# A gather stage with one engine fetching, in place of three: index columns copied by GpSimd

## The chip, the cores and the metric

The kernel runs on one NeuronCore of a Trainium2 chip. The metric is the device time of one execution in microseconds (us), the median of the runs shown. In this text PE is TensorE, DVE is VectorE, ACT is ScalarE, POOL is GpSimd and SP is SyncE; ACTq, SPq and POOLq are the instructions that such an engine's own sequencer executes (register work, waits, DMA issues).

## The reference

The model is two graph layers in one. A layer norm and a two-step graph convolution come first; the second half is an edge network, and it is the part that the change touches:

```python
h = relu(layernorm(x))                                   # 6250 nodes x 128
w = silu(edge_attr @ We1 + be1) @ We2 + be2              # 200000 edges, 64 -> 128 -> 128
m = w * (h[src] @ Wlin)                                  # a row of a node table for each edge
agg = segment_sum(m, dst, 6250)                          # edges are sorted by dst
x = x + h + silu(agg @ Wn1 + bn1) @ Wn2 + bn2
```

`h @ Wlin` is computed once for each node and stored in device memory as `lin_table`, 6272 rows of 128 fp32. For each of the 200000 edges one row of 512 bytes is then fetched by the index `src`.

## The kernel before

The edges are cut into tiles of 128 and groups of 8 tiles (U = 8), 196 groups in all. Four groups make a turn (RING = 4), 49 turns (ITERS), and each group of a turn has its own slot `s` of the buffers. The first turn and the last are written out, the 47 between are a loop. The last turn has 27 tiles, as the edges end there.

For one group the five engines do this:

- GpSimd (`gather`, L542; `gather_turn`, L583) issues one indirect DMA for each tile. It reads 128 indices from one column of `idx[:, s, :]` and brings 128 rows of `lin_table` into `gat[:, s, j, :]`. Before a group it waits for the indices (`lin.idx_ready`, L585 and L586) and for the slot to be free (`msg_ready`, L586 and L587).
- ScalarE (`edge_act`, L783) copies the transposed edge attributes out of PSUM (L786) and applies two SiLUs (L791). It then waits until the gathers of a group have landed and copies the 8 index columns of the group four further on from `idx_all` (`after_gather`, L672; `next_idx`, L665 and L666).
- TensorE turns the edge attributes (`turn_ea`), multiplies by We1 (`layer1`, L1543) and We2 (`layer2`, L1554), and sums messages with one-hot matrices (`group_sums`, L1571).
- VectorE forms the messages from the gathered rows (`messages`, L1185, products at L1208), makes the one-hot matrices (L1212) and adds the sums to `agg` (L1225).
- SyncE loads the edge attributes (`load_ea`).

In each of the 47 loop turns one tile, the last of the fourth group (`ASIDE`), isn't gathered by GpSimd. Its 128 rows are fetched one at a time by plain DMAs of 512 bytes: 72 by SyncE and 56 by ScalarE (`fetch_rows`, L382, issues at L390, with the row numbers loaded into registers at L386). SyncE issues 18 and ScalarE 14 of them in every group. VectorE takes this tile from a buffer of its own (L1202 and L1204). Nothing plans the order: each engine's instructions run as they are written, and semaphores tie the engines together.

Of the kernel before, what the change touches and what calls it, by code (L numbers as in the profile page):

```python
# [14 lines left out]
P = 128  # L15
# [35 lines left out]
ASIDE = U - 1  # L51
PICKS = ITERS - 2
SP_ROWS = 72
ACT_ROWS = P - SP_ROWS
ROW_BYTES = F * 4
# [7 lines left out]
assert SP_ROWS % RING == 0 and ACT_ROWS % RING == 0 and PICKS % 2 == 1  # L63


def gnn_kernel(nc, x, src, dst, edge_attr, W1, b1, W2, b2, We1, be1, We2, be2, Wlin, Wn1, bn1, Wn2, bn2, out):
    ctx = ExitStack()
    with ctx:
# [122 lines left out]
        aside = [table_w[:, i * F:(i + 1) * F] for i in range(2)]  # L191
        sp_list = part(table_w, 2 * F, PICKS * SP_ROWS, int32)[0:1, :].rearrange("a (k r) -> a k r", r=SP_ROWS)
        act_list = part(tmsg_f, 0, PICKS * ACT_ROWS, int32)[0:1, :].rearrange("a (k r) -> a k r", r=ACT_ROWS)
# [141 lines left out]
        lists_in = sem("lists_in")  # L335
        lists_ready = sem("lists_ready")
        sp_rows_in = [sem(f"sp_rows_in{i}") for i in range(2)]
        act_rows_in = [sem(f"act_rows_in{i}") for i in range(2)]
# [40 lines left out]

        row_names = itertools.count()  # L380

        def fetch_rows(eng, table, k, par, chunk, first, here, rows_in):  # L382

            nth = next(row_names)
            regs = [eng.alloc_register(f"row{nth}_{n}") for n in range(here)]
            eng.load(regs, table[:, bass.ds(k - 1, 1), chunk * here:(chunk + 1) * here].rearrange("a k r -> a (k r)"))  # L386
            for n in range(here):
                row = first + chunk * here + n
                at = eng.snap(regs[n], donate=True, min_val=0, max_val=(NB * P - 1) * ROW_BYTES)
                eng.dma_start(aside[par][row:row + 1, :].bitcast(uint8), lin_bytes[:, bass.ds(at, ROW_BYTES)]).then_inc(rows_in[par], 16)  # L390
            for reg in regs:
                eng.free_register(reg)
# [15 lines left out]
        def _(sp):  # L408
# [70 lines left out]
            of_picks = src[RING * GE:(PICKS + 1) * RING * GE].rearrange("(a k e) -> a k e", a=1, e=RING * GE)  # L479
            picked = ((RING - 1) * U + ASIDE) * P  # L480
            sp.dma_start(sp_list, of_picks[:, :, picked:picked + SP_ROWS]).then_inc(lists_in, 16)
            sp.dma_start(act_list, of_picks[:, :, picked + SP_ROWS:picked + P]).then_inc(lists_in, 16)
            sp.wait_ge(lists_ready, 2)

            def load_turn(it, par=None):
                for s in range(RING):
                    sp.wait_ge(ea_turned, it * RING + (s - RING + 1))
                    load_ea(it * RING + s, s)
                    if par is not None:
                        fetch_rows(sp, sp_list, it - 1, par, s, 0, SP_ROWS // RING, sp_rows_in)  # L490
            load_turn(1)
            with sp.Fori(0, PICKS // 2) as i:
                load_turn(i * 2 + 2, 1)
                load_turn(i * 2 + 3, 0)
            for s in range(RING):
                g = (ITERS - 1) * RING + s
                sp.wait_ge(ea_turned, g - RING + 1)
                fetch_rows(sp, sp_list, PICKS, 1, s, 0, SP_ROWS // RING, sp_rows_in)
# [21 lines left out]
        def _(pool):  # L520
# [59 lines left out]
            def linear_rows(s, j):  # L580
                return gat[:, s, j, :]

            def gather_turn(it, tiles):  # L583
                for s in range(RING):
                    pool.wait_ge(lin.idx_ready, it * RING + (s + 1))  # L585
                    pool.wait_ge(msg_ready, (it * RING + (s - RING + 1)) * 2)  # L586
                    pool.sem_inc(passed, 1)  # L587
                    gather(lin, lin_table, linear_rows, s, tiles if s == RING - 1 else U)
            for s in range(RING):
                pool.wait_ge(lin.idx_ready, s + 1)  # L590
                gather(lin, lin_table, linear_rows, s)
            with pool.Fori(1, ITERS - 1) as it:
                gather_turn(it, ASIDE)
# [4 lines left out]
        def _(act):  # L598
# [184 lines left out]
            def edge_act(g, rows=None):  # L783
# [8 lines left out]
                if rows is not None:  # L792
                    if rows[2] == 0 and not isinstance(rows[0], int):
                        act.wait_ge(msg_ready, (rows[0] - 1) * (2 * RING))
                        act.sem_inc(passed, 1)
                    fetch_rows(act, act_list, rows[0], rows[1], rows[2], SP_ROWS, ACT_ROWS // RING, act_rows_in)

            first_idx(lin)
            edge_act(0)
            act.wait_ge(lists_in, 32)  # L800
            act.activation(act_list, act_list, ACT.Copy, scale=float(ROW_BYTES)).then_inc(lists_ready, 1)
            act.activation(sp_list, sp_list, ACT.Copy, scale=float(ROW_BYTES)).then_inc(lists_ready, 1)
            act.wait_ge(lists_ready, 2)
            act.wait_ge(ln2.stored, 16 * (BATCHES + 1))
# [5 lines left out]
            act_turn(0, 1)  # L810
# [840 lines left out]
```

## Time and profile before

| | us |
|---|---|
| median of 3 runs (3532.57 to 3533.1) | 3532.86 |
| profiled execution | 3530.82 |
| its span, from the first to the last instruction | 3529.1 |
| PE, DVE, ACT, POOL busy | 2883.0, 2119.8, 961.0, 1448.7 |
| mean granted TensorE clock, as a share of 2.4 GHz | 0.898 |

The first 43% of the span belong to the graph convolution, where GpSimd has next to nothing to do; the edge stage follows. A busy share of the whole span is therefore an average over stages with different limits, and the rows below are taken from the edge stage except where they say otherwise.

### The profile page before, as it was taken

What the parts mean: (1) busy time and instruction counts of PE and PEld (TensorE: products, weight loads), DVE (VectorE), ACT (ScalarE), POOL (GpSimd) and SP (SyncE); (2) the same over time, 40 slices, a digit from 0 to 9 for tenths busy, and PEclk for the clock granted to TensorE, in tenths of its full rate; (3) what the DMA queues carried; (4) which work ended last, traced back from release to release, by engine and by line L of the source; (5) the groups of instructions that cost most, each with busy time, mean ns of one, the idle gap of its engine ahead of it and who ended that gap; (6) DMA issues with size and microseconds to landing.
All of it is one profiled execution on the core that took longest, in us unless ns stands there. A gap on an engine that the chain in (4) does not pass through costs nothing.

```text
span 3529.1 us, 82895 instructions
## 1 busy us (share of the span) xinstructions
PE 2883.0 (82%) x19882; PEld 2110.7 (60%) x19883; DVE 2119.8 (60%) x4806; ACT 961.0 (27%) x2058; POOL 1448.7 (41%) x1549
## 2 busy tenths in 40 slices
PE   5979999999999969977777777776777777777778
PEld 4742456777777769945555555555555555555556
DVE  7999999999999853444443443443344344344345
ACT  4110234455666511122212112111121221211212
POOL 0000000000000000057777777777767777777774
PEclk8989999999999989978888888888888888888889
DMA  2000011222222269833333333333333333333332
GB/s 61 0 0 0 38 56 74 92 92 111 111 111 111 110 267 349 308 82 82 78 82 79 81 79 76 79 79 76 79 74 78 77 77 79 77 78 79 76 76 79
DMA packets 289446, 325.50 MB, mean 92 GB/s; under 512 B 236303, under 2 KB 249640, under 8 KB 276606
## 3 DMA queue, kind: packets, MB, share of 16 engines
q1 hardware_dynamic: 234382, 218.90, 18.8%
q0 software_dynamic: 49504, 102.66, 11.1%
q14 instruction: 277, 2.27, 0.2%
q10 hardware_dynamic: 5264, 1.36, 0.2%
q8 instruction: 19, 0.31, 0.0%
HBM read 237.69 MB, written 85.09 MB: 91 GB/s over the span
## 4 chain that ended last, share of the span: by engine, by line
PE 44%; ACTq 26%; issue 18%; DVE 5%; ACT 4%; POOL 2%; DVEq 1%; DMA 0%; SPq 0%; POOLq 0%
ACTq L390 19%; PE pb L1395 9%; PE pa L1543 9%; PE pa L1395 9%; PE pc L1389 6%; ACTq L386 6%; PE pd L1389 5%; ACT shared L786 3%; PE pd L1353 3%; POOL shared L544 2%; PE pf L1355 1%; DVE shared L1030 1%; PE pb L1480 1%; DVE loop L1030 1%; DVEq L1030 0%
## 5 line engine op out<-in xcount | busy, mean ns | idle before, releaser
L544 POOL DMA_INDIRECT shared<-lin_table,idx x1516 | 1433.7, 946 | 538.6 <-issue 445.4
L1543 PE MATMUL pa<-shared,we_sb 64*128 64x512 f32 x784 | 309.6, 877 | 489.4 <-ACT shared L786 489.2
L573 POOL DMA_DIRECT2D lin_table<-c x12 | 9.3, 771 | 1500.4 <-issue 1311.2
L1225 DVE TENSOR_TENSOR agg<-agg,pf 128x128 f32 x98 | 28.2, 288 | 744.1 <-PE pf L1571 702.3
L1554 PE MATMUL pb<-we_sb,shared 128*128 128x128 f32 x3136 | 460.0, 290 | 0.0
L1554 PEld LDWEIGHTS pb<-we_sb,shared 128*128 128x128 f32 x3136 | 384.6, 193 | 89.8 <-issue 89.4
L1030 DVE TENSOR_SCALAR shared<-col_h,shared 128x784 bf16<-128x784 f16 x1092 | 402.7, 416 | 5.2 <-issue 4.3
L1543 PEld LDWEIGHTS pa<-shared,we_sb 64*128 64x128 f32 x784 | 77.9, 243 | 526.8 <-ACT shared L786 525.7
L666 ACT ACTIVATE idx<-idx_all 128x8 int32 (+1 forms) x196 | 40.5, 208 | 1153.4 <-issue 1153.4
L791 ACT ACTIVATE shared<-pa,be_col 128x512 f32<-128x512 f32 x392 | 248.2, 684 | 359.8 <-PE pa L1543 359.8
L1208 DVE TENSOR_TENSOR shared<-pb,shared 128x512 f32<-128x512 f32 x345 | 233.0, 686 | 174.8 <-DMA shared<-lin_table,idx 117.6
L1395 PE MATMUL pb<-shared,c 128*128 128x392 bf16 x1568 | 303.9, 329 | 1.6 <-DVE shared L1030 0.9
L1571 PEld LDWEIGHTS pf<-shared 128*128 128x128 f32 x1568 | 283.9, 279 | 2.9 <-DVE shared L1212 2.1
L1571 PE MATMUL pf<-shared 128*128 128x128 f32 x1568 | 283.3, 358 | 1.9 <-DVE shared L1212 1.9
L1389 PE MATMUL pc<-table_sb,shared 128*128 128x192 bf16 x2450 | 237.0, 248 | 34.3 <-DVE table_sb L975 33.7
L1389 PEld LDWEIGHTS pc<-table_sb,shared 128*128 128x128 bf16 x2450 | 226.1, 142 | 48.9 <-issue 34.7
L1212 DVE TENSOR_TENSOR shared<-pe_iota,dl_f 128x1024 f32<-128x1024 f32 x196 | 239.9, 1224 | 6.7
L1535 PEld LDWEIGHTS pd<-ident,shared 128*128 128x128 f32 x784 | 111.2, 179 | 218.0 <-issue 218.0
L697 ACT ACTIVATE shared<-pa 128x784 bf16<-128x784 f32 x196 | 161.2, 822 | 285.8 <-PE pa L1395 285.8
L1212 DVE TENSOR_TENSOR shared<-pe_iota,dst_f 128x1024 f32<-128x1024 f32 x196 | 237.9, 1214 | 0.0
L697 ACT ACTIVATE shared<-pb 128x784 bf16<-128x784 f32 x196 | 161.5, 824 | 268.7 <-PE pb L1395 268.7
L1389 PE MATMUL pd<-table_sb,shared 128*128 128x192 bf16 x2352 | 225.4, 246 | 0.0
(238 smaller groups left out, 4092.4 us busy)
## 6 DMA issues: line engine op xcount, KB each, us to landing
adjacency<-shared SPq DMA_DIRECT2D x49, 1568.0 KB, 5.6
shared<-adjacency SPq DMA_DIRECT2D x49, 1568.0 KB, 8.5
table_sb<-lin_table SPq DMA_DIRECT2D x3384, 0.5 KB
shared<-in_edge_attr_dram SPq DMA_DIRECT2D x195, 256.0 KB
table_sb<-lin_table ACTq DMA_DIRECT2D x2632, 0.5 KB
shared<-lin_table,idx POOLq DMA_INDIRECT x1516
lin_table<-c POOLq DMA_DIRECT2D x12, 256.0 KB, 7.1
out_dram<-xr SPq DMA_DIRECT2D x12, 256.0 KB
```

What stands on the lines that cost most here:

```text
L390: eng.dma_start(aside[par][row:row + 1, :].bitcast(uint8), lin_bytes[:, bass.ds(at, ROW_BYTES)]).then_inc(rows_in[par], 16)
L544: pool.indirect_dma_start(out=dest(s, j), out_offset=None, in_=table, in_offset=bass.IndirectOffsetOnAxis(ap=idx[:, s, j:j + 1], axis=0)). ...
L697: act.activation(adj[i][:, w * WC:(w + 1) * WC].rearrange("p (h c) -> p h c", h=2), win_ps[w % 2][:, :, 0:WC // 2], ACT.Copy, accum_out=co ...
L791: act.activation(act_t[:, h, :], pa[:, h, :], ACT.Silu, bias=be1_col[:, :]).then_inc(hid_act, 1)
L1030: return dve.tensor_scalar(to, col_h[:, :], keys[i][:, ahead:KC][:, bass.ds(tile, 1)], float(-WC * w), ALU.subtract, ALU.is_equal)
L1208: dve.tensor_tensor(msgs[s % 2][:, h, :, :], pb[:, h, :].rearrange("p (i f) -> p i f", f=F), rows[:, h, :, :], ALU.mult).then_inc(msg_read ...
L1212: return dve.tensor_tensor(to[:, :, :], iota_ps.rearrange("p (a d) -> p a d", a=1).to_broadcast([P, U, P]), bc(offsets, P), ALU.is_equal)
L1389: last = pe.matmul(bank[:, 0:TW], by_source[:, h, :], table_sb[:, h, :], start=(h == 0), stop=(h == NB - 1))
L1395: last = pe.matmul(ps[:, h, 0:WC // 2], lo, col[:, h * WC // 2:(h + 1) * WC // 2], start=first, stop=end)
L1543: pe.matmul(pa[:, h, :], we1_sb[half, :], ea_t[half, :], start=True, stop=True).then_inc(hid_mm, 1)
L1554: last = pe.matmul(pb[:, h, i * F:(i + 1) * F], act_t[:, h, i * P:(i + 1) * P], we2_sb[:, :], start=False, stop=(i == 3))
L1571: last = pe.matmul(lin_sums[s % 2], msgs[s % 2][:, h, i, :], hot_f[s % 2][:, 2 * i + h, :], start=(h == 0 and i == 0), stop=(h == 1 and i ...
```

## The change

ScalarE and SyncE fetch no more rows, and ScalarE copies no more index columns in this stage. GpSimd gathers all 32 tiles of a turn, and copies each column of indices itself: two columns at the head of a group, then one more before each gather, always two tiles ahead of the gather that uses it. A gather waits for its own column by the count of `lin.idx_ready`. VectorE takes every tile from the same buffer.

```diff
-ASIDE = U - 1
-PICKS = ITERS - 2
-SP_ROWS = 72
-ACT_ROWS = P - SP_ROWS
...
-        def fetch_rows(eng, table, k, par, chunk, first, here, rows_in):
...
-                eng.dma_start(aside[par][row:row + 1, :].bitcast(uint8), lin_bytes[:, bass.ds(at, ROW_BYTES)]).then_inc(rows_in[par], 16)
...
-            def linear_rows(s, j):
-                return gat[:, s, j, :]
+            def column(g, s, j):
+                pool.tensor_copy(idx[:, s, j:j + 1], idx_all[:, bass.ds(g * U + j, 1)]).then_inc(lin.idx_ready, 1)
+
+            def linear_gather(g, s, before, tiles=U):
+                column(g, s, 0)
+                column(g, s, 1)
+                for j in range(tiles):
+                    pool.wait_ge(lin.idx_ready, before + (j + 1))
+                    if j + 2 < tiles:
+                        column(g, s, j + 2)
+                    else:
+                        pool.sem_inc(passed, 1)
+                    pool.indirect_dma_start(
+                        out=gat[:, s, j, :], out_offset=None, in_=lin_table,
+                        in_offset=bass.IndirectOffsetOnAxis(ap=idx[:, s, j:j + 1], axis=0)).then_inc(lin.gathered[s], 16)
 
             def gather_turn(it, tiles):
                 for s in range(RING):
-                    pool.wait_ge(lin.idx_ready, it * RING + (s + 1))
                     pool.wait_ge(msg_ready, (it * RING + (s - RING + 1)) * 2)
                     pool.sem_inc(passed, 1)
-                    gather(lin, lin_table, linear_rows, s, tiles if s == RING - 1 else U)
+                    linear_gather(it * RING + s, s, it * (RING * U) + s * U, tiles if s == RING - 1 else U)
...
             with pool.Fori(1, ITERS - 1) as it:
-                gather_turn(it, ASIDE)
+                gather_turn(it, U)
...
-            def act_turn(it, par=None):
+            with act.Fori(0, ITERS - 1) as it:
                 for s in range(RING):
-                    edge_act(it * RING + (s + 1), None if par is None else (it + 1, par, s))
-                    after_gather(lin, it, s, 1 if s == RING - 1 else 0)
...
+                    edge_act(it * RING + (s + 1))
```

On GpSimd, in the loop over turns, one group and the head of the next stand like this before. ISA and REGISTER_ALU are register instructions of its sequencer, DMA is a gather, and what an instruction waits for stands in brackets.

```order
L586 ISA [waits lin_idx_ready]
L544 DMA shared<-lin_table,idx 128x128 [waits msg_ready]
L544 DMA shared<-lin_table,idx 128x128 x7
L585 REGISTER_ALU
L586 ISA [waits lin_idx_ready]
L544 DMA shared<-lin_table,idx 128x128 [waits msg_ready]
L544 DMA shared<-lin_table,idx 128x128 x7
L585 REGISTER_ALU
```

Eight gathers follow each other with nothing between them, and the index wait is for ScalarE. In the changed kernel, on the same engine in the same loop, the head of a group and its first two gathers stand like this; COPY is the copy of one index column.

```order
L540 ISA [waits msg_ready]
L540 COPY idx<-idx_all 128x1
L540 ISA
L540 COPY idx<-idx_all 128x1
L546 ISA
L540 ISA [waits lin_idx_ready]
L540 COPY idx<-idx_all 128x1
L551 DMA shared<-lin_table,idx 128x128
L546 REGISTER_ALU
L540 ISA [waits lin_idx_ready]
L540 COPY idx<-idx_all 128x1
L551 DMA shared<-lin_table,idx 128x128
```

A copy and a register instruction with a wait now stand ahead of each of the first six gathers of a group, and the wait is for GpSimd's own copies. ScalarE's round for one group, in its loop, is this before; the loads at L386 and the DMAs at L390 are the row fetches.

```order
L785 REGISTER_ALU [waits ea_turned]
L786 ACTIVATE shared<-pd 128x512 [waits hid_mm]
L788 REGISTER_ALU
L790 REGISTER_ALU [waits hid_mm]
L791 ACTIVATE shared<-pa,be_col 128x512 [waits w_mm]
L788 REGISTER_ALU
L791 ACTIVATE shared<-pa,be_col 128x512 [waits w_mm,hid_mm]
L386 ISA
L386 TENSOR_LOAD tmsg
L390 DMA table_sb<-lin_table 1x512 x14
L666 ISA [waits lin_gathered1]
L666 ACTIVATE idx<-idx_all 128x8
```

In the changed kernel the same round is this.

```order
L755 REGISTER_ALU [waits ea_turned]
L756 ACTIVATE shared<-pd 128x512 [waits hid_mm]
L758 REGISTER_ALU
L760 REGISTER_ALU [waits hid_mm]
L761 ACTIVATE shared<-pa,be_col 128x512 [waits w_mm]
L758 REGISTER_ALU
L761 ACTIVATE shared<-pa,be_col 128x512 [waits w_mm,hid_mm]
```

The load, the 14 DMAs, the wait for the gathers and the copy of the columns are gone from it.

## Rows read from the trace of the kernel before

**Rows 1.** The page: span, busy us of each engine, the chain that ended last.
```profile
span 3529.1 us, 82895 instructions
...
PE 2883.0 (82%) x19882; PEld 2110.7 (60%) x19883; DVE 2119.8 (60%) x4806; ACT 961.0 (27%) x2058; POOL 1448.7 (41%) x1549
...
ACTq L390 19%; PE pb L1395 9%; PE pa L1543 9%; PE pa L1395 9%; PE pc L1389 6%; ACTq L386 6%; PE pd L1389 5%; ACT shared L786 3%; PE pd L1353 3%; POOL shared L544 2%; PE pf L1355 1%; DVE shared L1030 1%; PE pb L1480 1%; DVE loop L1030 1%; DVEq L1030 0%
```

**Rows 2.** Stretches, gather line alone: length, busy us (gathers), clock, DMA share, GB/s.
```profile
1562.83:2067.10 504.27, 381.17 (x403) 0.84 0.32 81
2070.80:3454.90 1384.10, 992.88 (x1050) 0.84 0.31 77
1522.70:3493.48 1970.78, 1433.74 (x1516) 0.85 0.31 78
```

**Rows 3.** The gather line: what ended GpSimd's idle time (us, times).
```profile
  issue: 445.4, 1436
  DVE shared L1208: 73.1, 41
  ACT idx L666: 17.9, 36
```

**Rows 4.** Timeline of ScalarE and GpSimd: start us, us, instruction, idle before.
```profile
2065.98 0.94 POOL L544 DMA_INDIRECT shared<-lin_table,idx  x1 [0.30 <-issue]
...
2069.72 0.21 ACT L666 ACTIVATE idx<-idx_all 128x8 int32 x1 [5.54 <-issue]
...
2070.81 0.94 POOL L544 DMA_INDIRECT shared<-lin_table,idx  x1 [3.89 <-ACT idx L666]
...
2109.48 0.21 ACT L666 ACTIVATE idx<-idx_all 128x8 int32 x1 [5.58 <-issue]
...
2110.57 0.95 POOL L544 DMA_INDIRECT shared<-lin_table,idx  x1 [1.00 <-DVE shared L1208]
```

**Rows 5.** Timeline of ScalarE, one round ahead of the copy at 2109.48.
```profile
2099.68 0.21 ACT L666 ACTIVATE idx<-idx_all 128x8 int32 x1 [6.93 <-issue]
2099.80 0.59 ACT L786 ACTIVATE shared<-pd 128x512 f32<-128x512 f32 x1
2102.63 1.27 ACT L791 ACTIVATE shared<-pa,be_col 128x512 f32<-128x512 f32 x2 [2.24 <-PE pa L1543]
2104.82 4.42 ACTq L390 DMA_DIRECT2D table_sb<-lin_table  x14
```

**Rows 6.** VectorE's additions, the last gather, and TensorE in the second stretch.
```profile
3462.35 0.29 DVE L1225 TENSOR_TENSOR agg<-agg,pc 128x128 f32 x1 [1.72 <-PE pc L1571]
...
3468.58 0.29 DVE L1225 TENSOR_TENSOR agg<-agg,pf 128x128 f32 x1 [1.71 <-PE pf L1571]
...
3492.52 0.95 POOL L544 DMA_INDIRECT shared<-lin_table,idx  x1 [0.31 <-issue]
...
2070.80:3420.90 1350.10, 995.79 (x5546) 0.84 0.31 77
```

**Rows 7.** Timeline of GpSimd at the start of the program.
```profile
0.36 0.10 POOL L1641 MEMSET const-float32-0.0<- 128x1 f32 x1 [0.36 <-issue]
0.39 0.10 POOL L1641 MEMSET const-float32-1.0<- 128x1 f32 x1
...
3.50 0.20 POOL L529 MEMSET zeros_b<- 128x128 bf16 x1
3.65 0.09 POOL L530 MEMSET eps_col<- 128x1 f32 x1
...
4.98 0.29 POOL L537 TENSOR_SCALAR_AFFINE_SELECT agg<-agg 128x128 f32<-128x128 f32 x1 [0.16 <-POOL agg L535]
5.23 0.74 POOL L539 TENSOR_SCALAR_AFFINE_SELECT ident<-ident 128x128 f32<-128x128 f32 x1
```

**Rows 8.** The index wait of GpSimd's sequencer: duration ns min/median/max, first and last us.
```profile
L586 POOLq FUSED_REGOPS  x141: 37/37/48, 1547.7 to 3439.6; - x141
L586 POOLq ALU_OP  x47: 35/35/39, 1577.6 to 3450.4; - x47
```

More of the change, by code:

```diff
@@ L3 @@
 from contextlib import ExitStack
-import itertools
 fp32 = mybir.dt.float32
@@ L378, in bank_rows @@
             return row_banks[n][2 * k + q // 4][0:1, (q % 4) * P:(q % 4) * P + (G1 if k else P)]
-        row_names = itertools.count()
-        def fetch_rows(eng, table, k, par, chunk, first, here, rows_in):
[L384 to L389, printed above, removed]
-                eng.dma_start(aside[par][row:row + 1, :].bitcast(uint8), lin_bytes[:, bass.ds(at, ROW_BYTES)]).then_inc(rows_in[par], 16)
-            for reg in regs:
-                eng.free_register(reg)
         def group_span(eng, regs, g):
@@ L477, in _ @@
             sp.wait_ge(ln2.stored, 16 * (BATCHES + 1))
[L479 to L485, printed above, removed]
+            with sp.Fori(1, ITERS - 1) as it:
                 for s in range(RING):
@@ L780, in _, with edge_act @@
             batch_steps(BATCHES, 1)
-            def edge_act(g, rows=None):
+            def edge_act(g):
                 act.wait_ge(ea_turned, g + 1)
@@ L791, in edge_act @@
                     act.activation(act_t[:, h, :], pa[:, h, :], ACT.Silu, bias=be1_col[:, :]).then_inc(hid_act, 1)
[L792 to L798, printed above, removed]
-            edge_act(0)
[L800 to L804, printed above, removed]
-            def act_turn(it, par=None):
-                for s in range(RING):
-                    edge_act(it * RING + (s + 1), None if par is None else (it + 1, par, s))
-                    after_gather(lin, it, s, 1 if s == RING - 1 else 0)
-            act_turn(0, 1)
-            with act.Fori(0, PICKS // 2) as i:
-                act_turn(i * 2 + 1, 0)
-                act_turn(i * 2 + 2, 1)
-            act_turn(PICKS)
+            edge_act(0)
+            with act.Fori(0, ITERS - 1) as it:
+                for s in range(RING):
+                    edge_act(it * RING + (s + 1))
             for s in range(RING - 1):
@@ L1183, in _, with messages @@
             dve.sem_inc(passed, 1)
-            def messages(g, turns, s, par=None, before_it=None, rows_of=U):
+            def messages(g, turns, s, tiles=U):
                 rows = gat[:, s, :, :].rearrange("p (i h) f -> p h i f", h=2)
-                if s == RING - 1:
-                    dve.wait_ge(lin.gathered[s], (turns - 1) * (16 * ASIDE) + (16 * U if rows_of == U else 16 * (1 + rows_of)))
-                else:
-                    dve.wait_ge(lin.gathered[s], turns * (16 * U))
+                dve.wait_ge(lin.gathered[s], turns * (16 * U) - 16 * (U - tiles))
                 dve.sem_inc(passed, 1)
-                if par is not None:
-                    dve.wait_ge(sp_rows_in[par], before_it * (16 * SP_ROWS) + 16 * SP_ROWS)
-                    dve.sem_inc(passed, 1)
-                    dve.wait_ge(act_rows_in[par], before_it * (16 * ACT_ROWS) + 16 * ACT_ROWS)
-                    dve.sem_inc(passed, 1)
                 for h in range(2):
                     dve.wait_ge(w_mm, g * 2 + (h + 1))
-                    if h == 1 and par is not None:
-                        own = RING - 1
-                        dve.tensor_tensor(msgs[s % 2][:, h, 0:own, :], pb[:, h, 0:own * F].rearrange("p (i f) -> p i f", f=F),
-                                          rows[:, h, 0:own, :], ALU.mult)
-                        dve.tensor_tensor(msgs[s % 2][:, h, own, :], pb[:, h, own * F:RING * F], aside[par], ALU.mult)\
-                           .then_inc(msg_ready, 1)
-                        continue
                     dve.tensor_tensor(msgs[s % 2][:, h, :, :], pb[:, h, :].rearrange("p (i f) -> p i f", f=F),
@@ L1247, in _ @@
             one_hots(0, 0)
-            def message_turn(it, par=None, before_it=None):
+            with dve.Fori(0, ITERS - 1) as it:
                 for s in range(1, RING + 1):
@@ L1265, in _ @@
                 group_span(dve, span, g - 1)
-                messages(g, ITERS, s, rows_of=LAST_TILES if s == RING - 1 else U)
+                messages(g, ITERS, s, tiles=LAST_TILES if s == RING - 1 else U)
                 one_hots(g, s)
```

29 lines of the change are left out of this document (2 added, 27 removed).

## The prediction

> **What bounds the kernel now.** The page's summary misleads at first sight: TensorE is the busiest engine with 82% of the span, and the chain that ended last is put down to TensorE and to ScalarE's DMA issues [rows 1]. The change touches only the edge stage, the last 56% of the span, so I read that stage alone. The stretches of the gather line show it beginning at 1522.70 us and its last gather ending at 3493.48 us, 1970.78 us for 1516 gathers [rows 2]. Up to turn 13 there are 403 gathers in 504.27 us, 1.2513 us each, and a turn of 31 lasts 38.79 us. From then on 1050 gathers take 1384.10 us, 1.318 us each. The clock is 0.84 in both. So in the first stretch GpSimd alone sets the pace: a gather of 0.95 us and 0.30 us of idle time, again and again. In the second something makes it late.
>
> The list of what ended GpSimd's idle time names it only in part: 1436 gathers stood behind 0.31 us of "issue", 36 are put down to ScalarE's copy of the index columns (L666), 41 to VectorE's products (L1208) [rows 3]. The timeline corrects the second name. At 2070.81 us a gather starts 0.88 us after the end of ScalarE's copy (2069.72 + 0.21). At 2110.57 us one that is put down to VectorE also starts 0.88 us after such a copy ended (2109.48 + 0.21) [rows 4]. The same copy is late both times, and 0.88 us is the price of a wait for it. That copy is late because ScalarE works through a fixed round for each group: the copy, the transposed attributes, two SiLUs, 14 row fetches of 4.42 us, the next copy, 9.80 us in all from 2099.68 to 2109.48 [rows 5]. With TensorE's answers between, four such rounds take longer than 38.79 us of gathers, and the POOL queue waits at the head of a turn. What the row fetches spare GpSimd is so given back as waits.
>
> The consumers are not the limit. After the last fetch, VectorE's additions follow each other at 6.23 us a group (3462.35, 3468.58) [rows 6]. Even in the slow stretch TensorE is busy 995.79 us of 1350.10 us, 7.54 us for each of the 132 groups [rows 6], against 10.2 us that a group takes. The end is fixed too: from the last gather's end (3492.52 + 0.95 [rows 6]) to the end of the span (3529.1 [rows 1]) are 35.6 us.
>
> **What is removed.** All waits of the POOL queue for ScalarE go; 47 tiles (one in each loop turn) come back to GpSimd, which then has 1516 + 47 = 1563 gathers. At the pace of the undisturbed stretch, 1562 x 1.2513 + 0.95 = 1955.5 us against 1970.78 now: **-15.3 us**. The late starts that vanish (some 74 us) pay for the 47 gathers (59 us). ScalarE loses 2632 fetches and SyncE 3384; neither queue sets the pace afterwards, so I count nothing more. They cost the gathers' own pace nothing that a row shows: the stretch at 1.2513 us holds 13 turns of fetches [rows 2].
>
> **What is added inside a group.** Each gather has a copy of one index column, 128x1, on the same engine. Of the eight copies, three stand at the head of the group (next part) and five stand between gathers: 195 x 5 = 975. The copy needs an index two gathers later, so nothing waits for its result; the question is what its slot costs. The trace has no such copy. The nearest rows are the first instructions of GpSimd [rows 7]: writes of 128x1 start 0.03 us apart, a write of 128x128 takes 0.15 us to the next start, and the select that reads and writes 128x128 takes 0.25 us. Taking the 0.12 us of the further 127 columns off the select leaves 0.13 us for a read and a write of one column. So the bounds are 0 (hidden in the 0.30 us idle before a gather, which speaks for no gain, as the gather still follows in order) and 0.25 us; 0.03 and 0.13 are the likely ends. I take 0.10, nearer the select because a copy also reads: **+97.5 us** (0 to 244).
>
> By these rows the duration column would mislead: a 128x1 write lasts 0.10 us and the next one starts after 0.03 us. The Trainium skill (Perfetto Trace Analysis, GPSIMD Engine Instruction) says that GpSimd spans should be judged by spacing from start to start, and these rows agree. Another of its pages (GPSIMD Engine Reference, Performance pitfalls for Q7 kernels) puts about 102 cycles on each small read command, not overlapped with the one before; at the 1.2 GHz of its specifications an estimate by that page is 0.03 + 0.085 = 0.115 us a copy and 112 us in place of 97.5. No row here shows a read of that size.
>
> **What is added at the head of a group.** This is the largest term. In the loop the wait for the first column's copy is on a register instruction (L540 ISA), which GpSimd's own sequencer executes, as the waits at L586 are now (188 of them, kind POOLq) [rows 8]. Today the sequencer passes that wait long before it matters, and the gather behind it starts after the usual 0.30 us. In the change the awaited copy stands on the same engine behind the last gather of the group before, so it cannot be done before that gather is. Behind the wait stand the third copy and the first gather, and no gather can be queued ahead; VectorE's products wait for that gather's rows, and TensorE's sums for the products. So the idle time becomes: start of the copy after the gather's end, 0.03 to 0.30 us (0.10 taken); its run, 0.09 us as of a 128x1 write to 0.29 us as of the select (0.12 taken) [rows 7]; from its end to the gather's start the 0.88 us of [rows 4], where a wait on the same kind of instruction was released by a copy. That is 1.10 us in place of 0.30 us, +0.80 us (0.70 to 1.17). The loop has 47 x 4 = 188 such heads: **+150 us** (132 to 220). The other two head copies run in that time. In the eight groups outside the loop the wait is on the copy itself; a wait of GpSimd for its own write took 0.16 us [rows 7], so some 0.4 us each, **+3 us**.
>
> **Sum.** -15.3 + 97.5 + 150 + 3 = +235 us. On the profiled execution's 3530.82 us that is 3766 us. The median shown, 3532.86, is 2.04 us above that execution, so the forecast is **3768 us**, 6.7% slower. Adding the low ends (copies 0.03 us, heads 0.70) gives +149 and 3682; adding the high ends gives +452 and 3985. A group then lasts some 11.3 us, which leaves TensorE's 7.5 us well covered.
>
> **Rivals.**
> - The heads are covered: the first copy runs beside the last gather, or the release is short. Then -15.3 + 97.5, and 195 heads cost three copies each, 59 us: 3674 at most, and 3615 if these run free. For it: GpSimd has idle time before every gather. Against: the 0.88 us appears at both late starts of [rows 4], with different waits. Chance 0.17.
> - The copies cost nothing and the heads stay: -15.3 + 150 + 3, 3671 us. For it: 0.03 us spacing. Chance 0.14.
> - Faster: the copies disappear in the 0.30 us and the heads too. Then only the first term stands, 3518 us, 0.4% faster. It is decided at 15.3 / 1563 = 0.010 us for each gather: if copies and heads together cost less than that, the change wins, and a write's spacing alone is three times it. It would go further, beyond 3518, only if a gather became shorter behind a copy; nothing in the rows shows a gather under 0.94 us. Chance 0.06.
> - Every gather waits: the sequencer does not get ahead again inside a group, and the five gathers behind a copy pay 0.80 us each as well. 975 x 0.80 = 780 more, 4548 us. Against: the awaited column is copied two gathers earlier, some 2.6 us, and 0.88 us fits in. Chance 0.05.
> - The forecast as summed: 0.58.
>
> **How the numbers follow.** The likeliest case is 3768 with 3682 to 3985 as its outer ends, both of which need all terms at one end. The second and third cases lie at 3615 to 3674. I take 3610 to 3880, which leaves out the faster case, the every-gather case and the top of the first. About 0.2% (7 us) is what a measurement can tell from no change. The forecast, the first, second and fourth case are slower and hold 0.94; I move 0.04 of it to the neighbourhood of zero, for copies and heads that are both nearly hidden, 0.03 to no change and 0.01 to faster: faster 0.07, same 0.03, slower 0.90.
>
> **What would show it.** In the changed profile the idle time of gathers should fall in three kinds: 0.30 us for the two without a copy before them, about 0.4 us for five, about 1.1 us for the first of a group. If the first of a group shows 0.3 to 0.5, the head term is wrong. If the gathers behind copies are 1.25 us apart, the copy term is. The turn should last about 45.2 us (32 x 1.2513 + 20 x 0.10 + 4 x 0.80) and be even, and ScalarE should show no wait for gathers. The forecast fails as a whole if the gather itself changes its 0.95 us, or if a consumer appears as what ended GpSimd's idle time.

## The result, and the profile after

The changed kernel takes **3754.18 us** (median of 8 runs, 3752.06 to 3758.73), the kernel before 3532.98 us beside it (8 runs): a ratio of 1.0625, 95% interval 1.0613 to 1.0636. It is slower by 221 us; the forecast was 3768.

The page of the changed kernel (span, busy us of each engine, chain that ended last) answers to [rows 1]:

```profile
span 3746.3 us, 74398 instructions
...
PE 3069.7 (82%) x19882; PEld 2230.6 (60%) x19883; DVE 2093.6 (56%) x4759; ACT 902.9 (24%) x1859; POOL 1802.2 (48%) x3159
...
POOL 34%; PE 33%; issue 24%; DVE 4%; POOLq 3%; DVEq 1%; DMA 0%; ACT 0%; SPq 0%; ACTq 0%
```

The chain now runs through GpSimd, where before it was put down to ScalarE's queue. TensorE still has 82% and still is not the bound.

What the edge stage lasts now, over all engines (length, then busy us of PE, PEld, DVE, ACT, POOL, clock, DMA share, GB/s), answers to the last row of [rows 2]:

```profile
1520.30:3711.49 2191.19, 1654.34 (x8188) 1187.08 (x8188) 785.23 (x1168) 343.83 (x588) 1786.88 (x3123) 0.78 0.28 70
```

2191.19 us against 1970.78: the whole loss of 217.2 us in the span lies here (+220.4, and 3.2 us less around it). TensorE's mean granted clock is lower here too, 0.78 of 2.4 GHz against 0.85. That isn't what costs: the spacing of GpSimd's gathers alone accounts for the loss (below), and e3_act_columns, with 0.82 in this stage, is faster than the kernel before. What ended the gathers' idle time (us, times), and who waits for the gathers, answers to [rows 3]:

```profile
  POOL idx L540: 239.6, 1126
  issue: 150.9, 430
...
  DVE shared L1144: 1399.0, 195
```

No consumer and no ScalarE is left among the releasers. VectorE's products now wait for gathers in every group but one, 1399.0 us in all (117.6 us and 25 times before). The timeline of GpSimd across the border of two groups (start us, us, instruction, idle before) shows why:

```profile
2403.12 0.95 POOL L551 DMA_INDIRECT shared<-lin_table,idx  x1 [0.30 <-issue]
2404.38 0.94 POOL L551 DMA_INDIRECT shared<-lin_table,idx  x1 [0.30 <-issue]
2405.33 0.54 POOL L540 COPY idx<-idx_all 128x1 int32 x3
2406.36 0.97 POOL L551 DMA_INDIRECT shared<-lin_table,idx  x1 [0.50 <-POOL idx L540]
2407.33 0.20 POOL L540 COPY idx<-idx_all 128x1 int32 x1
2407.68 0.96 POOL L551 DMA_INDIRECT shared<-lin_table,idx  x1 [0.15 <-POOL idx L540]
2408.64 0.20 POOL L540 COPY idx<-idx_all 128x1 int32 x1
2409.00 0.97 POOL L551 DMA_INDIRECT shared<-lin_table,idx  x1 [0.15 <-POOL idx L540]
```

The last two gathers of a group have no copy ahead of them and start 1.25 us apart. At the head, 1.98 us pass from gather to gather (2404.38 to 2406.36), with three copies in between. Inside the group a copy stands before each gather and the pace is 1.32 us (2406.36, 2407.68, 2409.00). There is a fourth kind that I had not foreseen; here at gather 209 (counted from 0):

```profile
1809.40 0.96 POOL L551 DMA_INDIRECT shared<-lin_table,idx  x1 [0.50 <-POOL idx L540]
1810.36 0.20 POOL L540 COPY idx<-idx_all 128x1 int32 x1
1812.42 0.96 POOL L551 DMA_INDIRECT shared<-lin_table,idx  x1 [1.85 <-issue]
```

3.02 us between two gathers, where 1.32 is usual, and nothing that the profile names ended the wait. It occurs 15 times, at gathers 113, 209, 305 and so on to 1457, every 96 of them (three turns): always the second gather of a turn's third group.

By the spacing of all gathers in the trace, with 1.249 us (median where no copy stands before) as the base, the stage changes by: base, 1562 x 1.249 + 0.96 - 1970.78 = -18.9; copies inside groups +72.0; heads +141.8; the 15 pauses +25.5. That is +220.4.

### The profile page after: what moved, and what is told of

Same layout as the page of the kernel before. It is cut to its first block, busy times and chain, and to the rows that moved or that the text cites. A ratio compares the mean times of both kernels' runs of the same rounds, so it can differ in the third digit from the quotient of the medians.

```text
span 3746.3 us, 74398 instructions
## 1 busy us (share of the span) xinstructions
PE 3069.7 (82%) x19882; PEld 2230.6 (60%) x19883; DVE 2093.6 (56%) x4759; ACT 902.9 (24%) x1859; POOL 1802.2 (48%) x3159
## 4 chain that ended last, share of the span: by engine, by line
POOL 34%; PE 33%; issue 24%; DVE 4%; POOLq 3%; DVEq 1%; DMA 0%; ACT 0%; SPq 0%; ACTq 0%
POOL shared L551 26%; PE pb L1323 8%; PE pa L1323 8%; POOL idx L540 8%; PE pc L1317 5%; PE pd L1317 5%; PE pd L1281 3%; POOLq L540 2%; PE pf L1283 1%; PE pb L1408 1%; DVE shared L982 1%; DVE loop L982 1%; POOLq L546 0%; DVEq L982 0%; PE pa L1401 0%
## 5 line engine op out<-in xcount | busy, mean ns | idle before, releaser
L551 POOL DMA_INDIRECT shared<-lin_table,idx x1563 | 1499.1, 959 | 391.5 <-POOL idx L540 239.6
L1144 DVE TENSOR_TENSOR shared<-pb,shared 128x512 f32<-128x512 f32 x392 | 252.4, 686 | 1399.0 <-DMA shared<-lin_table,idx 1399.0
L1482 PE MATMUL pb<-we_sb,shared 128*128 128x128 f32 x3136 | 675.6, 383 | 0.0
L1482 PEld LDWEIGHTS pb<-we_sb,shared 128*128 128x128 f32 x3136 | 576.4, 275 | 133.3 <-issue 132.9
L1478 PE MATMUL pb<-be_parts,ones 3*128 3x512 bf16 x392 | 191.4, 488 | 536.9 <-DVE shared L1144 536.9
L1478 PEld LDWEIGHTS pb<-be_parts,ones 3*128 3x128 bf16 x392 | 36.9, 94 | 603.8 <-issue 593.6
L1471 PE MATMUL pa<-shared,we_sb 64*128 64x512 f32 x784 | 328.9, 930 | 0.7 <-ACT shared L756 0.7
L540 POOL COPY idx<-idx_all 128x1 int32 (+1 forms) x1563 | 290.0, 194 | 14.3 <-DMA lin_table<-c 1.3
L1317 PEld LDWEIGHTS pd<-table_sb,shared 128*128 128x128 bf16 x2352 | 215.7, 142 | 12.9
L1323 PEld LDWEIGHTS pb<-shared,c 128*128 128x128 bf16 x1568 | 168.9, 113 | 76.0 <-DVE shared L982 12.4
```

Source lines behind the costliest of these rows:

```text
L540: pool.tensor_copy(idx[:, s, j:j + 1], idx_all[:, bass.ds(g * U + j, 1)]).then_inc(lin.idx_ready, 1)
L551: pool.indirect_dma_start(out=gat[:, s, j, :], out_offset=None, in_=lin_table, in_offset=bass.IndirectOffsetOnAxis(ap=idx[:, s, j:j + 1], ...
L1144: dve.tensor_tensor(msgs[s % 2][:, h, :, :], pb[:, h, :].rearrange("p (i f) -> p i f", f=F), rows[:, h, :, :], ALU.mult).then_inc(msg_read ...
L1317: last = pe.matmul(bank[:, 0:TW], by_source[:, h, :], table_sb[:, h, :], start=(h == 0), stop=(h == NB - 1))
L1323: last = pe.matmul(ps[:, h, 0:WC // 2], lo, col[:, h * WC // 2:(h + 1) * WC // 2], start=first, stop=end)
L1471: pe.matmul(pa[:, h, :], we1_sb[half, :], ea_t[half, :], start=True, stop=True).then_inc(hid_mm, 1)
```

## The experiments

Six variants gather all 1563 tiles on GpSimd and differ only in who copies the index columns, when and how often, so they form a ladder (medians; ratio to the kernel before, run beside each):

| variant | us | ratio, 95% |
|---|---|---|
| ScalarE copies (e3_act_columns) | 3509.50 | 0.9943 [0.9926, 0.996] |
| GpSimd, 8 columns in one copy, a group ahead (e5_group_ahead) | 3527.91 | 0.999 [0.9981, 1.0] |
| GpSimd, single columns, two gathers ahead across the border (e1_rolling) | 3626.50 | 1.0275 [1.0257, 1.0292] |
| GpSimd, 8 columns in one copy at the head (e2_head_only) | 3677.82 | 1.0421 [1.0404, 1.0439] |
| the change | 3754.18 | 1.0625 [1.0613, 1.0636] |
| the change with each inner copy twice (e7_copies_twice) | 3858.42 | 1.0923 [1.0905, 1.0941] |

**The heads and the copies, each alone.** e1_rolling carries the two-ahead copying over the border of the groups, so that no gather stands behind a copy just issued; the wait for the free slot moves ahead with them:

```diff
-            def linear_gather(g, s, before, tiles=U):
-                column(g, s, 0)
-                column(g, s, 1)
+            def linear_gather(g, s, before, tiles=U, following=U):
...
+                    elif j + 2 - tiles < following:
...
+                        column(g + 1, (s + 1) % RING, j + 2 - tiles)
```

> The change with one thing undone: the copies run two tiles ahead across the border of a group as well (the first two columns of a group are copied before the last two gathers of the group before), so no group begins with copies and a wait for them. All 8 copies of a group now stand between gathers. Theory (the 1.05 us idle before the first gather of a group is a wait of GpSimd's sequencer behind its own copy, with no gather queued): 188 heads fall from 1.05 to 0.30 us idle, -139 us; three more copies per group stand between gathers at 0.068 us each, +40 us; the pause of 1.70 us in every third turn is hidden again, as a gather is queued while it lasts, -25 us: about 3630 us. Rival (the head is long because three copies run there one after the other): the copies are only spread, nothing is gained, about 3750 us.

Measured 3626.50 (theory 3630, rival 3750). Every place in a group has a pitch of 1.318 to 1.320 us; the heads are gone. The list of releasers of its gathers:

```profile
  POOL idx L540: 237.5, 1495
  issue: 10.8, 68
```

Nearly every gather now has the 0.15 us behind a copy, none the 0.50. Against the change it saves 127.7 us.

e2_head_only does the reverse, one copy of all 8 columns at the head and none inside:

```diff
-            def linear_gather(g, s, before, tiles=U):
-                column(g, s, 0)
-                column(g, s, 1)
+            def linear_gather(g, s, tiles=U):
+                columns(g, s)
+                pool.wait_ge(lin.idx_ready, g + 1)
+                pool.sem_inc(passed, 1)
...
-                    pool.wait_ge(lin.idx_ready, before + (j + 1))
...
```

> The other half of the change alone: one copy of all 8 columns at the head of a group, one wait for it, then 8 gathers with nothing between. Theory (the head is a wait, and its length does not hang on the number of copies): heads stay at about 1.05 us idle, the five copies between gathers go (-66 us), the pause stays exposed: about 3688 us. Rival (the head is long because of three copies in a row): with one copy it falls to about 0.5 us idle, 3754 - 66 - 103 = 3585 us.

Measured 3677.82 (theory 3688, rival 3585). Its timeline of GpSimd at a border:

```profile
2406.81 0.94 POOL L547 DMA_INDIRECT shared<-lin_table,idx  x1 [0.30 <-issue]
2407.75 0.20 POOL L540 COPY idx<-idx_all 128x8 int32 x1
2408.76 0.97 POOL L547 DMA_INDIRECT shared<-lin_table,idx  x1 [0.81 <-POOL idx L540]
2410.03 0.95 POOL L547 DMA_INDIRECT shared<-lin_table,idx  x1 [0.30 <-issue]
```

The copy starts the moment the gather ends, and the gather behind it comes 0.81 us after the copy's end; the next is back at 0.30. So a head costs 1.95 - 1.25 = 0.70 us even with one copy in place of three, 137 us for 195 of them. This run has the pauses as well. Its whole excess over e3_act_columns and the inner copies add up to the change: (3677.82 - 3509.50) + 72.0 = 240 us above e3_act_columns, against 245 measured.

**The copy twice.** To price the inner copy without its neighbours, each was doubled, the second into a buffer that nobody reads:

```diff
                     if j + 2 < tiles:
                         column(g, s, j + 2)
+                        if j > 0:
+                            pool.tensor_copy(again[:, j:j + 1], idx_all[:, bass.ds(g * U + (j + 2), 1)])
```

> The change with the cost of one copy between gathers doubled: behind each of the five copies between the gathers of a group stands a second one of the same column into a buffer that nothing reads, 975 more copies. Theory (a copy takes a slot of 0.13 us, of which the idle time before a gather covers about half, so that 0.068 us show; the second finds no more cover): 0.13 us each, +127 us, about 3881 us. Rival (a copy simply costs 0.07 us): +66 us, about 3820 us.

Measured 3858.42, between the two forecasts (3881 and 3820). The span is 3859.9 us against 3746.3: 113.6 us for 975 copies, 0.116 us each. Its timeline:

```profile
2406.36 0.20 POOL L541 COPY idx<-idx_all 128x1 int32 x1
2406.48 0.19 POOL L551 COPY again<-idx_all 128x1 int32 x1
2406.82 0.96 POOL L554 DMA_INDIRECT shared<-lin_table,idx  x1 [0.15 <-issue]
```

The second copy starts 0.12 us after the first, and this is its price. The first costs 0.07, since the 0.30 us idle before a gather shrinks to 0.15 behind it (the gather itself lasts 0.96 us there, 0.95 elsewhere): a copy is covered in part, once. The duration column (0.20) is the price of neither.

**What the change gave up.** e3_act_columns keeps all gathers on GpSimd and leaves the copies with ScalarE as before:

```diff
-            def column(g, s, j):
-                pool.tensor_copy(idx[:, s, j:j + 1], idx_all[:, bass.ds(g * U + j, 1)]).then_inc(lin.idx_ready, 1)
...
+                    pool.wait_ge(lin.idx_ready, it * RING + (s + 1))
...
+                    gather(lin, lin_table, linear_rows, s, tiles if s == RING - 1 else U)
...
+                    after_gather(lin, it, s)
```

> The other part of the change alone: no rows fetched by SyncE and ScalarE and all 32 tiles of a turn gathered by GpSimd, but ScalarE copies the 8 index columns as in the kernel before. Theory (the first term of the sum): 1563 gathers at 1.2504 us and no late starts, -16 us against before: about 3516 us, turns of 40.0 us. Rival (ScalarE's wait for the landed gathers alone makes the columns late, without the row fetches): late starts stay, 47 gathers more, about 3590 us.

Measured 3509.50 (theory 3516, rival 3590): 0.6% faster than the kernel before, although GpSimd gathers 47 tiles more. Its gathers' waits (us, times, longest us):

```profile
POOL shared L503 <- issue: 475.9, 1562, 0.3
```

Not one gather is late. So the first term of the forecast was sound on its own (it gave 3518 for a change without any cost); what made the change slow is the copies on GpSimd, with the waits and pauses that they expose.

e5_group_ahead leaves GpSimd the copying, but once a group, a group ahead, between the second and third gather; the wait for the free slot again stands ahead of the copy:

```diff
+                    if j == 2 and not last:
...
+                        columns(g + 1, (s + 1) % RING)
```

> GpSimd gathers all tiles and copies the columns itself as in the change, but all 8 columns in one copy, ahead of the third gather of the group before: no copy and no wait at a head, one copy per group instead of eight. Theory (heads and copies between gathers are all that the change costs beside its 47 gathers): against the run with ScalarE's copies (3509.5 us) one copy per group at 0.07 us, +14 us: about 3523 us. Rival (a wait of GpSimd's sequencer for its own engine costs by itself, wherever its copy stands): heads stay long, above 3600 us.

Measured 3527.91 (theory 3523, rival above 3600). The gather behind the copy and the next start 0.060 and 0.025 us later than usual; the head is a gather like any other. 18.4 us over e3_act_columns, 0.094 us for each of 195 copies.

e6_fetch_and_ahead puts that copy into the kernel before, where the row fetches stay:

```diff
+                    if j == 2 and not last:
...
+                        columns(g + 1, (s + 1) % RING)
...
-                    after_gather(lin, it, s, 1 if s == RING - 1 else 0)
```

> The kernel before with the row fetches kept, and only the index columns moved: GpSimd copies the 8 columns of a group in one copy ahead of the third gather of the group before; ScalarE copies none and waits for no gather. It tests what made the gathers of the kernel before late. Theory (the late starts are ScalarE's copies, delayed by its round of 9.8 us): they go, and turns come down from 40.95 us to about 39.2 us, four of ScalarE's rounds: about 3475 us. Rival (the round of the consumers, with the fetches in it, is what limits, and the copies only show it): turns stay at 40 to 41 us, about 3530 us.

Measured 3515.85 (0.995 [0.9932, 0.9969]), between the two and nearer the rival. Until turn 18 a turn lasts 39.15 us, which is 38.79 and four copies of 0.09; then 39 to 43 again. ScalarE keeps its fetches, loads and branch there, and its turn is GpSimd's, 40.6 us in the middle of the stage, where the theory had 39.2. GpSimd's waits from 2400 to 3400 us name VectorE, since the wait for a free slot now stands before the copy (us, times, longest us):

```profile
POOL idx L581 <- DVE shared L1216: 23.6, 15, 3.2
```

That ScalarE's round holds up the messages, and these the slot, is inferred from the equal turns.

**Why the kernel before was late: ScalarE's share of the fetches.** e10_half_on_scalar halves ScalarE's fetches and leaves 28 of the 128 rows of each fetched tile out; VectorE's wait for ScalarE's rows is lowered to match (not shown):

```diff
-                    fetch_rows(act, act_list, rows[0], rows[1], rows[2], SP_ROWS, ACT_ROWS // RING, act_rows_in)
+                    fetch_rows(act, act_list, rows[0], rows[1], rows[2], SP_ROWS, ACT_ROWS // (2 * RING), act_rows_in)
```

> The kernel before with half of ScalarE's row fetches left out: it issues 7 per group in place of 14, SyncE its 18 as before; 28 of the 128 rows of the fetched tile are not fetched, so that part of the messages is formed from other data. It tests the reading of the kernel before without loading SyncE more, as the run with 88 rows on SyncE did. Theory (ScalarE's round, 9.8 us with 14 fetches, makes the gathers late): the round falls by 7 x 0.32 us, turns come to 31 gathers, 38.8 us, without late starts: about 3458 us. Rival (SyncE's fetches or the products are what is late): turns stay at 40 to 41 us, about 3530 us.

Measured 3455.62 (0.9776 [0.976, 0.9793]); the median spacing of gathers is 1.250 us and the longest in the stage 1.33. SyncE's part is unchanged in it, so SyncE is not what made the gathers late.

The trace of the kernel before shows why the late starts begin only after 13 turns of the loop. Here are the copy of a group's columns and the first gather of that group, early and ten turns later:

```profile
1577.92 0.21 ACT L666 ACTIVATE idx<-idx_all 128x8 int32 x1 [5.31 <-issue]
...
1601.58 0.94 POOL L544 DMA_INDIRECT shared<-lin_table,idx  x1 [0.30 <-issue]
...
1987.55 0.21 ACT L666 ACTIVATE idx<-idx_all 128x8 int32 x1 [5.29 <-issue]
...
1989.47 0.94 POOL L544 DMA_INDIRECT shared<-lin_table,idx  x1 [0.30 <-issue]
```

The copy is 23.5 us early first (1601.58 - 1578.13) and 1.7 us ten turns later (1989.47 - 1987.76). ScalarE's turn is 40.96 us from the first turns on (409.63 / 10) and GpSimd's 38.79 (387.89 / 10), so ScalarE loses 2.2 us a turn until its lead is gone. From there GpSimd keeps ScalarE's pace, some 41 us a turn.

Three kernels compute the whole result with another split of the 128 rows, 88/40, 76/52 and 80/48 between SyncE and ScalarE in place of 72/56; each is one line:

```diff
-SP_ROWS = 72
+SP_ROWS = 80
```

> The kernel before with one number changed: of the 128 rows of the fetched tile SyncE takes 88 instead of 72 and ScalarE 40 instead of 56, so ScalarE issues 10 fetches per group instead of 14. Theory (the late starts of the kernel before come from ScalarE's round of 9.80 us, which is longer than a group's gathers): the round falls by 4 x 0.32 us to 8.5 us, the late starts go, -74 us: about 3460 us, turns of 38.8 us. Rival 1 (the late starts have another cause, VectorE's products as the profile names them): unchanged, 3533 us. Rival 2 (SyncE's 22 fetches per group come too late for VectorE): turns longer than 39 us with a wait of VectorE for the fetched rows, above 3480 us.

> The kernel before with 76 of the fetched tile's rows on SyncE and 52 on ScalarE (72 and 56 before): 19 and 13 fetches per group. With 22 and 10 SyncE came too late (3802 us); with ScalarE's fetches halved and SyncE's kept, the late starts were gone (3456 us). Theory (ScalarE's round is what is late, and SyncE still has room for one more fetch per group): the round falls by 0.32 us, 1.3 us a turn, of the 2.2 us that a turn is late: about 3490 us. Rival (SyncE has no room either): 3560 us or more.

> The same with 80 rows on SyncE and 48 on ScalarE, 20 and 12 fetches per group. Theory (room on SyncE): 2.5 us a turn less for ScalarE, no late starts left, about 3460 us. Rival (SyncE full already): 3600 us or more.

Measured: 88 gives 3801.74 (1.077 [1.0752, 1.0788]), 76 gives 3593.93 (1.0178 [1.0161, 1.0195]), 80 gives **3450.83** (0.9771 [0.9755, 0.9788]). The theories of e4_more_on_sync and e11_sync76 fell, and the rivals in which SyncE comes too late came true; e12_sync80 came out by its theory. 80 is the version that beats both kernels, by 2.3% and 8.1%. That 76 is bad and 80 good isn't a matter of the number of fetches. With 88 the products wait for fetched rows, as this row of their releasers says (us, times; with 76 it is 443.8, 45):

```profile
  DMA table_sb<-lin_table: 850.1, 46
```

SyncE's timeline of the same kernel (fetches of three groups and the loads of edge attributes between them):

```profile
2408.56 7.02 SPq L390 DMA_DIRECT2D table_sb<-lin_table  x22
2415.84 0.40 SPq L473 DMA_DIRECT2D shared<-in_edge_attr_dram  x1
2418.27 7.51 SPq L390 DMA_DIRECT2D table_sb<-lin_table  x22
2425.99 0.40 SPq L473 DMA_DIRECT2D shared<-in_edge_attr_dram  x1
2431.27 7.02 SPq L390 DMA_DIRECT2D table_sb<-lin_table  x22
```

After the first load of edge attributes, 2.0 us pass before the fetches; after the second, 4.9. What stands there is the load of the row numbers into registers (L386). Its durations (min/median/max ns), with 72/56:

```profile
L386 ACTq TENSOR_LOAD <-tmsg x188: 1245/2297/3262, 1534.3 to 3441.7; - x188
L386 SPq TENSOR_LOAD <-table_sb x188: 1555/2729/3872, 1554.9 to 3462.1; - x188
```

with 76/52:

```profile
L386 ACTq TENSOR_LOAD <-tmsg x188: 1042/2987/3064, 1532.6 to 3486.4; - x188
L386 SPq TENSOR_LOAD <-table_sb x188: 1759/4042/4073, 1550.7 to 3521.7; - x188
```

with 80/48:

```profile
L386 ACTq TENSOR_LOAD <-tmsg x188: 802/960/972, 1530.9 to 3341.0; - x188
L386 SPq TENSOR_LOAD <-table_sb x188: 1361/1367/1412, 1547.7 to 3359.1; - x188
```

and with 88/40:

```profile
L386 ACTq TENSOR_LOAD <-tmsg x188: 1024/1780/2404, 1532.7 to 3683.5; - x188
L386 SPq TENSOR_LOAD <-table_sb x188: 1777/3248/4677, 1552.1 to 3728.9; - x188
```

Twenty numbers load in 1.37 us every time. Eighteen take 1.56 and 3.85 in turn, nineteen 1.76 once in four and 4.04 three times, twenty-two 1.79 and 4.65 in turn. The four loads of a turn begin at entry 0, n, 2n and 3n of a list. With 7, in e10_half_on_scalar, ScalarE's takes 1.15 once in four and 1.72 three times. In all nine pairs of engine and count (SyncE 18, 19, 20, 22; ScalarE 14, 13, 12, 10, 7), a load that begins at a multiple of four entries is short and every other is long. That the position does it is read from this pattern; a list padded to multiples of four was not run.

SyncE's turn follows. Fetches and loads take 4 x 6.05 + 13.9 = 38.1 us with 76, and 4 x 7.02 + 12.9 = 41.0 with 88; its turns last 42.1 with 76, and with 88 45.2 and 48.3 in turn, as every second has the slow branch told below. 42.1 and 45.2 are some 4 us more than the sums, for the attributes and the register work around them. Both are longer than GpSimd's 38.7, so the rows come late. With 80 it is 4 x 6.38 + 5.5 + 4 = 35.0, which fits, and GpSimd's waits are those of an undisturbed queue:

```profile
POOL shared L544 <- issue: 456.5, 1496, 0.3
```

A second thing left ScalarE's round with 80/48. In the kernel before, its timeline at the end of a loop pass reads

```profile
2057.35 0.21 ACT L666 ACTIVATE idx<-idx_all 128x8 int32 x1 [7.24 <-issue]
2060.07 0.60 ACT L786 ACTIVATE shared<-pd 128x512 f32<-128x512 f32 x1 [2.51 <-issue]
```

where 0.12 us is the usual distance between these two starts [rows 5]. By the trace 2.37 us pass between the branch that closes the loop (L811) and the next instruction. The page counts packets that load instructions; with 72/56

```profile
q14 instruction: 277, 2.27, 0.2%
```

and with 80/48

```profile
q14 instruction: 168, 1.38, 0.1%
```

From 1700 to 3300 us there are 99 of them with 72/56 and none with 80/48, where the branch takes 0.18 us. ScalarE's branch is slow with 14 and 13 fetches in a group and quick with 12, 10 and 7; SyncE's is quick with 18 to 20 and slow (2.54 us) with 22. The loop holds two turns, and the longest late starts in the kernel before come every 62 gathers, which is two turns. The Trainium skill (Runtime: NRT & Kernel Launch, Instruction fetch mechanics) says that a taken branch to code outside the loaded window stalls until it is fetched; these traces agree in that the slow branch and the instruction packets come and go together, at some 2.2 us a pass. How much of the 82 us that 80/48 gains is owed to the loads (5.4 us less in ScalarE's turn), the fetches (2.5) and the branch (1.1) wasn't separated: in e10_half_on_scalar, too, all three are smaller. The late turns of the kernel before give an estimate: they last 39.7 and 42.3 us alternately, and the longer is the one with the branch. Without the slow branch some 0.9 of the 2.2 us that a turn takes beyond GpSimd's 38.8 would be left. No run changed the branch alone.

**The pauses.** Two runs asked what sets their place. e8_four_more makes four gathers, with a wait for their end, ahead of the first group; e9_four_later makes four between the first turn and the loop, and the loop waits for them later. The edit of e8_four_more:

```diff
+            for j in range(4):
+                pool.indirect_dma_start(
...
+            pool.wait_ge(extra_in, 64)
             for s in range(RING):
                 linear_gather(s, s, s * U)
```

> The change with four gathers more ahead of the first group, whose rows are overwritten: it costs some 9 us by itself and moves the count of gathers by 4 against the groups. In the change every 96th gather (the 18th, 114th, 210th and so on) starts 1.70 us late, the second of its group each time. Theory (GpSimd's sequencer pauses for a while once in 96 gathers, and the pause shows only where no gather is queued): the pause now meets the sixth gather of a group and is hidden, -25 + 9, about 3738 us. Rival (the late start belongs to a place in the loop): about 3763 us.

> The change with four gathers more again, now put between the first turn and the loop, into a buffer that nothing reads, and not waited for there (a wait that has long been met stands at the fourth group of each turn). In the run with four gathers ahead of all others, which waited for their landing, the late start stayed at the same gather of the edge stage. Theory (the pause comes once in 96 gathers, counted from the last time the queue had run empty): the pause now meets the sixth gather of a group and is hidden; -25 us and +5 us for the four, about 3734 us. Rival (the pause is tied to a place in the turns, whatever was gathered): late starts as before, about 3760 us.

Measured 3760.53 (1.0649 [1.0631, 1.0667]) and 3761.44 (1.0647 [1.0629, 1.0665]). With four more ahead, the pauses stay at the same gathers of the stage (113, 209, ...); with four later they move one turn on (145, 241, ...), again to the second gather of the third group and again 96 apart. A plain count of the gathers since the start would have moved them by four in both. Both theories fell, and both times are those of the rivals (3763 and 3760); but a place fixed in the turns, as the rivals have it, doesn't explain the move by one turn. No packet that loads instructions is seen in the changed kernel between 1576 and 3686 us, where all 15 pauses lie. What is shown is how they come to cost: at the same gathers e1_rolling has a pitch of 1.72 us (0.40 late), the change 3.02 (1.70 late), e2_head_only 2.82 (1.55), and the kernels that keep a queue of gathers without copies, e3_act_columns and e5_group_ahead, show none. The rows of GpSimd's own sequencer show the pause itself: at gather 209, from its register instruction at 1809.26 us to the next one at 1812.20, 2.94 us pass, where 0.59 is usual. In e1_rolling the gap is the same 2.94 us at all 15 places, but it begins 1.44 us before the first gather of the group and not 0.14, as the sequencer runs further ahead. So the sequencer stands still as long in both, and what it costs depends on how much is queued behind it. That the kernels without late gathers have the gap too isn't shown, as their sequencer has too few rows. What holds the sequencer up stays open.

## Why the prediction was right, and where not

The bound and its sign held: GpSimd's queue sets the stage, and the waits that the change removes are paid for by the 47 tiles that come back, while copies and heads are new. Step by step:

- **Removed waits and 47 more gathers.** -15.3 forecast, -18.9 measured; the pace was 1.249 us and not 1.2513. e3_act_columns shows the term alone. The cause of the late starts was told incompletely. ScalarE's round was indeed what delayed the gathers (e10_half_on_scalar), but I made it of fetches and activations, and passed over the loads of the row numbers, though the chain showed them with 6% (ACTq L386 [rows 1]), and the slow branch. Four rounds of 9.80 us would be 39.2 us; ScalarE's turn was 40.96. Forecasts for e4_more_on_sync, e6_fetch_and_ahead and e11_sync76 fell for it.
- **Copies inside a group.** +97.5 forecast at 0.10 us, +72.0 measured at 0.07. This is the mis-sized term. The likely ends were 0.03 and 0.13 and the value lay between; I chose the side of the select and set aside the 0.30 us idle before a gather ("speaks for no gain"), but half of it is given up to the copy. The estimate from the Trainium skill (GPSIMD Engine Reference, Performance pitfalls for Q7 kernels), 0.115 us a copy, comes near what the second copy of e7_copies_twice costs (0.116), not the first; that a read command is what costs it, no run shows.
- **Heads.** +150 and 3 forecast at 0.80 us, +141.8 measured at 0.73 a head over all 195. The three pieces were 0.10, 0.12 and 0.88 us; the copy starts 0.01 us after the gather's end, lasts 0.20, and the gather follows 0.84 us after the first copy's end. The sum of 1.10 us is 1.05; the first two pieces were off by 0.09 and 0.08 in opposite directions. The rows of GpSimd's sequencer show where the 0.84 us go (medians): it passes the wait 0.08 us after the copy's end, reaches the register instruction behind the third copy and the gather 0.55 us later, and the gather starts 0.22 us after that. The 0.88 us, read from two late starts behind ScalarE's copy [rows 4], carried over to a copy on the same engine, within 0.04 us. This was the reading on which the size of the forecast rested.
- **The pauses** were in no step: 25.5 us. The gathers, copies and heads together were priced 40 us too high (3.6 + 25.5 + 11.2), and the pauses that were left out give 25.5 of it back. That the sum of 235 came near the 217 us of the two spans is owed in part to this, which was luck: the three foreseen terms alone measure 195 us.
- **Signs to look for.** Three kinds of idle time: 0.30, 0.36 with the copy in it, 1.05 (forecast 0.30, 0.4, 1.1). The turn is 44.4 us and not 45.2, and not even: every third has a pause and lasts 46.1 (45.0 on average). ScalarE no longer appears, as said.

Of the rivals, covered heads and free copies are both excluded by e1_rolling and e2_head_only, which price each alone. That every gather waits is excluded by the pitch of 1.32. The faster case would have needed under 0.010 us for a gather.

## What to carry to other kernels

Before an instruction is put into the queue of the engine that sets the pace, ask two things: what its start-to-start price is there, and whether something behind it waits for its result. The second cost 142 us here and vanishes when the same work is issued two gathers or a group earlier; the first cost 72 us and shrinks to 18 when eight small copies are one. And an engine's round is all that its sequencer does, loads of registers and loop branches included: these don't count as busy, so look at the time between rows too.

## What the hardware did that was not expected

- Loading 20 registers took 1.37 us, 18 took 1.56 or 3.85 according to where in the list the load begins, 22 up to 4.65.
- A loop's closing branch took 0.18 to 0.22 us, or 2.37 to 2.54 us where the loop's body had become longer, with instruction packets then seen in every pass.
- From the end of a copy that GpSimd's sequencer waits for to the start of the gather behind it 0.81 to 0.84 us passed, and 0.15 us behind a copy whose result that gather doesn't need.
- GpSimd's sequencer stood still for 2.94 us once in 96 gathers; the gather came 1.70 us late in the change, 0.40 in e1_rolling, where the sequencer had run further ahead.
